# Writing the first part of split weights on ScalarE instead of by casting DMAs

## What was changed

The casting DMAs are gone. ScalarE casts both pieces of a chunk from the staging buffers, at the part where the splitting of the chunk began before. The matmuls, VectorE's subtraction, the copies of the remainders and SyncE's next staging load all move one part later. One semaphore counts the casts, two for each chunk, in place of one semaphore for each pair of chunks.

```diff
--- before.py
+++ after.py
@@ -250,7 +250,7 @@
         s_gap, s_gexp = sem("s_gap"), sem("s_gexp")
         s_place_ps, s_slot = sem("s_place_ps"), sem("s_slot")
         s_sent = [sem(f"s_sent{n}") for n in range(2)]
-        s_hi = [sem(f"s_hi{n}") for n in range(HI_PAIRS)]
+        s_hi = sem("s_hi")
         s_stage_wide = [sem(f"s_stage_wide{n}") for n in range(STAGES)]
         s_stage_narrow = [sem(f"s_stage_narrow{n}") for n in range(NARROW_STAGES)]
         s_minus = sem("s_minus")
@@ -403,7 +403,7 @@
 
             def round_(i, par, m, pair):
                 for p in range(12):
-                    c = weight_chunk(i, p, 1)
+                    c = weight_chunk(i, p, 2)
                     if c is not None and c + STAGES < WEIGHT_CHUNKS:
                         load_weights(c + STAGES)
                     if p == 0 and i == FIRST_ROUND:
@@ -473,15 +473,6 @@
                 pool.affine_select(out=m[:, :], in_=m[:, :], compare_op=ALU.not_equal, fill=1.0, base=0,
                                    pattern=[[-1, P]], channel_multiplier=1).then_inc(s_start, 1)
             pool.wait_ge(s_start, 3)
-
-            def cast_weights(n):
-                at = n * HI_CHUNKS
-                pool.dma_start(gu_wide[:, :, :].rearrange("p (c a) n -> p c a n", a=2)[:, at:at + HI_CHUNKS, 0, :],
-                               gate_up[at:at + HI_CHUNKS, :, 0:WIDE].rearrange("c p n -> p c n")).then_inc(s_hi[n], 16)
-                pool.dma_start(gu_narrow[:, :, :].rearrange("p (c a) n -> p c a n", a=PARTS)[:, at:at + HI_CHUNKS, 0, :],
-                               gate_up[at:at + HI_CHUNKS, :, WIDE:].rearrange("c p n -> p c n")).then_inc(s_hi[n], 16)
-
-            cast_weights(0)
 
             def root(which, b):
                 pool.wait_ge(s_var[which], b + 1)
@@ -560,8 +551,6 @@
 
             def round_(i, par, m, pair):
                 tiles = runs_tiles(m)
-                if i == 0:
-                    cast_weights(1)
                 if tiles and not (isinstance(m, int) and m == 0):
                     send_back(m - 1, 2)
                 if last_round(i):
@@ -571,15 +560,11 @@
                     root(1, i - 2)
                 if tiles and not (isinstance(m, int) and m == 0):
                     send_back(m - 1, 3)
-                if 1 <= i <= 3:
-                    cast_weights(2 * i + 1)
                 if has(i, 2):
                     root(2, i - 2)
                     pool.wait_ge(s_x1, i - 1)
                     pool.dma_start(out[bass.ds((i - 2) * SEQ, SEQ), :].rearrange("(t p) d -> p t d", p=P),
                                    rows(x1)).then_inc(s_x1_saved, 16)
-                if i <= 2:
-                    cast_weights(2 * i + 2)
                 if has(i, 3) and not last_round(i):
                     dispatch(i - 3, 1 - par)
                 if tiles:
@@ -718,11 +703,18 @@
 
                     c = weight_chunk(i, p, 0)
                     if c is not None:
+                        act.wait_ge(s_stage_narrow[c % NARROW_STAGES], 16 * (c // NARROW_STAGES + 1))
+                        act.activation(gu_narrow[:, PARTS * c, :], stage_narrow[c % NARROW_STAGES], ACT.Copy
+                                       ).then_inc(s_hi, 1)
+                        act.wait_ge(s_stage_wide[c % STAGES], 16 * (c // STAGES + 1))
+                        act.activation(gu_wide[:, 2 * c, :], stage_wide[c % STAGES], ACT.Copy).then_inc(s_hi, 1)
+                    c = weight_chunk(i, p, 1)
+                    if c is not None:
                         act.wait_ge(s_left_ps, c + 1)
                         act.activation(gu_narrow[:, PARTS * c + 1, :], ps_left[:, 0:NARROW], ACT.Copy).then_inc(s_mid, 1)
                         if c > 0:
                             weight_last(c - 1)
-                    if weight_chunk(i, p, 2) == WEIGHT_CHUNKS - 1:
+                    if weight_chunk(i, p, 3) == WEIGHT_CHUNKS - 1:
                         weight_last(WEIGHT_CHUNKS - 1)
                     if runs_tiles(m) and p % 3 == 0:
                         rows_in(GROUP * m + p // 3 + 1)
@@ -957,7 +949,7 @@
                 if c == 0:
                     pe.wait_ge(s_minus, 1)
                 pe.wait_ge(s_stage_narrow[c % NARROW_STAGES], 16 * (c // NARROW_STAGES + 1))
-                pe.wait_ge(s_hi[c // HI_CHUNKS], 32)
+                pe.wait_ge(s_hi, 2 * c + 1)
                 wait(pe, s_mid, c)
                 pe.matmul(ps_left[:, 0:NARROW], identf[:, :], stage_narrow[c % NARROW_STAGES], start=True, stop=False)
                 pe.matmul(ps_left[:, 0:NARROW], minus_narrow[:, :], gu_narrow[:, PARTS * c, :], start=False, stop=True
@@ -981,12 +973,12 @@
                     rows_transposed(0, 0)
                 for p in range(12):
                     n, k = p // 3, p % 3
-                    c = weight_chunk(i, p, 0)
+                    c = weight_chunk(i, p, 1)
                     if c is not None:
                         if c > 0:
                             weight_last(c - 1)
                         weight_left(c)
-                    if weight_chunk(i, p, 2) == WEIGHT_CHUNKS - 1:
+                    if weight_chunk(i, p, 3) == WEIGHT_CHUNKS - 1:
                         weight_last(WEIGHT_CHUNKS - 1)
                     if not tiles:
                         attention_part(i, par, p)
@@ -1396,10 +1388,10 @@
                         logits_in(i, link3)
 
 
-                    c = weight_chunk(i, p, 0)
+                    c = weight_chunk(i, p, 1)
                     if c is not None:
                         dve.wait_ge(s_stage_wide[c % STAGES], 16 * (c // STAGES + 1))
-                        dve.wait_ge(s_hi[c // HI_CHUNKS], 32)
+                        dve.wait_ge(s_hi, 2 * c + 2)
                         dve.tensor_tensor(gu_wide[:, 2 * c + 1, :], stage_wide[c % STAGES],
                                           gu_wide[:, 2 * c, :].bitcast(fp32), ALU.subtract).then_inc(s_lo, 1)
                     if tiles:
```

## The computation

```python
x = L0_attn_base                                   # (16, 256, 256) bf16
x = x + _layernorm(attn(_layernorm(x), Wq, bq, Wk, bk, Wv, bv, Wo, bo))
# the expert layer, on the normalised x:
logits = xf @ router_w.T
top_v, top_i = jax.lax.top_k(logits, 2)
g = jnp.einsum('th,efh->etf', xf, gate_w)
u = jnp.einsum('th,efh->etf', xf, up_w)
y = jnp.einsum('etf,ehf->eth', jax.nn.silu(g) * u, down_w)
out = jnp.einsum('te,eth->th', combine, y)
```

## Baseline

| | |
|---|---|
| median of 3 runs | 726.47 us (723.2 to 728.23) |
| profiled execution, its own time | 725.83 us |
| its span | 724.0 us |
| TensorE matmul busy | 590.5 us (82%) |
| VectorE busy | 419.4 us (58%) |
| ScalarE busy | 381.9 us (53%) |
| GpSimd busy | 285.4 us (39%) |

### Its profile

One profiled execution on the slowest core, in us unless ns is written; L12 is line 12 of the kernel. 1 busy time (PEld: TensorE's weight loads), 2 busy tenths in 40 slices (PEclk: granted clock), 3 DMA queues, 4 the chain that ended last, 5 costly groups with the idle time before them and its releaser, 6 DMA issues. The chain is left out here.

```text
span 724.0 us, 14545 instructions
## 1 busy us (share of the span) xinstructions
PE 590.5 (82%) x3454; PEld 423.7 (59%) x3454; DVE 419.4 (58%) x1988; ACT 381.9 (53%) x1091; POOL 285.4 (39%) x354
## 2 busy tenths in 40 slices
PE   2557444599999999999999999999889999999300
PEld 1334323377777777777777776677557777677200
DVE  1688869687676867767687776755412221221080
ACT  3454435375675657567565756646534444444171
POOL 5133323343535435353543535345462222222171
PEclk9887878699999999999999999999999999999755
DMA  8987871446656666666666666656666666666496
GB/s 238 309 260 219 245 276 56 114 121 158 144 150 149 159 151 150 153 148 150 146 159 152 154 142 138 166 134 168 134 149 153 149 146 151 145 148 152 111 282 123
DMA packets 82496, 118.58 MB, mean 164 GB/s; under 512 B 9824, under 2 KB 45792, under 8 KB 82416
## 3 DMA queue, kind: packets, MB, share of 16 engines
q1 hardware_dynamic: 60000, 85.24, 39.8%
q0 software_dynamic: 22416, 32.40, 24.9%
HBM read 92.16 MB, written 26.88 MB: 164 GB/s over the span
## 5 line engine op out<-in xcount | busy, mean ns | idle before, releaser
L813 PE MATMUL bank<-arena 128*128 128x256 f32 (+1 forms) x852 | 237.7, 394 | 0.9 <-ACT arena L644 0.9
L1316 DVE TENSOR_TENSOR arena<-arena,bank 128x256 f32<-128x256 f32 (+1 forms) x213 | 82.2, 387 | 162.4 <-ACT arena L632 160.6
L793 PE MATMUL bank<-gu_wide,xT_buf 128*128 x568 | 169.6, 420 | 1.1 <-ACT xT_buf L638 0.6
L632 ACT ACTIVATE arena<-bank 128x256 f32<-128x256 f32 (+1 forms) x213 | 77.5, 364 | 162.8 <-PE bank L793 162.6
L813 PEld LDWEIGHTS bank<-arena 128*128 128x128 f32 (+1 forms) x852 | 139.6, 190 | 35.3 <-issue 25.6
L547 POOL DMA_INDIRECT expert_sum<-y_buf,meta x71 | 112.2, 1580 | 18.4 <-issue 10.7
L793 PEld LDWEIGHTS bank<-gu_wide,xT_buf 128*128 128x128 f32 x568 | 97.0, 190 | 36.8 <-issue 24.3
L488 POOL TENSOR_TENSOR ln_std<-ln_var,half 128x2 bf16<-128x2 bf16 x48 | 39.6, 825 | 179.5 <-DVE ln_var L1042 94.1
L524 POOL TENSOR_TENSOR pace<-half 128x1 bf16<-128x1 bf16 x87 | 17.4, 200 | 192.4 <-ACT y_buf L653 147.5
L801 PE MATMUL bank<-identf,arena 128*128 128x128 f32 (+1 forms) x426 | 81.9, 274 | 8.6 <-DVE arena L1316 8.6
L801 PEld LDWEIGHTS bank<-identf,arena 128*128 128x128 f32 (+1 forms) x426 | 56.1, 135 | 35.9 <-DVE arena L1316 13.6
(11 more groups left out here) (194 smaller groups left out, 898.5 us busy)
## 6 DMA issues: line engine op xcount, KB each, us to landing
arena<-in_down_dram SPq DMA_DIRECT2D x213, 256.0 KB, 2.9
gu_wide<-in_gate_up_dram POOLq DMA_DIRECT2D x8, 1024.0 KB, 7.2
arena<-in_gate_up_dram SPq DMA_DIRECT2D x16, 512.0 KB, 5.3
tile_rows<-dispatched SPq DMA_DIRECT2D x71, 65.0 KB, 2.2
work<-in_base_dram SPq DMA_DIRECT2D x32, 128.0 KB, 2.7
out_dram<-work POOLq DMA_DIRECT2D x16, 256.0 KB
expert_sum<-y_buf SPq DMA_DIRECT2D x16, 256.0 KB, 4.3
gu_narrow<-expert_sum SPq DMA_DIRECT2D x8, 512.0 KB, 7.3
```

The costliest lines, as they stand in the source:

```text
L632: act.activation(gated[k], ps_gu[k][:, 0:w], ACT.Silu).then_inc(s_gated, 1)
L793: last = pe.matmul(ps_gu[k][:, 0:w], x[:, n % 2, q // parts], weights.rearrange("p a n -> p (a n)"), start=(q == 0), stop=(q == CHUNKS * p ...
L813: last = pe.matmul(ps_out, hT[0:size, K % 2, q, :], down_w[0:size, K % DOWN_SLOTS, q * DIM:(q + 1) * DIM], start=(k == 0 and q == 0), stop ...
L1316: dve.tensor_tensor(gated[k], gated[k], ps_gu[k][:, w:2 * w], ALU.mult).then_inc(s_h, 1)
```

## Expected

VectorE was taken to set the pace before the expert tiles, in the first 126 us, TensorE from the first tile on. 726.5 - 8 - 2 + 3 = 719.5, called 719 us for possibly shorter later load waits; range 711 to 728.

## On the chip

Change in run time: -0.42%.

The changed kernel takes 723.03 us (median of 20 runs, 720.34 to 727.45) against 726.64 us before (20 runs). The ratio is 0.9958, with a 95% interval of 0.9941 to 0.9976: 3.6 us faster where 7.5 were forecast, and inside the 1% band.

A forecast was written before the change was run, and what follows sets the result against it.

The forecast's parts named there:

- the likelier band: Whole kernel: faster by over 1%, given a chance of 0.50, against 0.40 for within 1% and 0.10 for slower.
- The start: Before round 1: without casting traffic, bias near 7 us and second batch's rows near 15; round 1 begins about 8 us earlier.
- The later wait for a staged chunk: VectorE's 1.96 us wait until 37.42 us: the staged chunk should arrive in time, for another 2 us gained.
- The price of a cast: Sixteen added pairs on ScalarE: narrow about 0.46 us, wide about 1.06, a pair about 1.5, 24 us in all.
- What of it reaches the end: VectorE's subtraction and TensorE's remainder wait for ScalarE's casts: a tenth to a fifth of the added work, 3 us lost.

## Review

### Why the prediction was half right

The forecast was 719 us, a gain of 7.5; the kernel took 723.0 against 726.6 us, a gain of 3.6. The range of 711 to 728 held it, but the gain is less than half of the forecast, and the likelier band, faster by over 1%, missed. The main cause of the outcome is two things of opposite sign. The casting DMAs' traffic had delayed the first round by 8.1 us, and that came back in full. Then 5.3 us of it were lost again, mostly because TensorE and VectorE wait for casts that ScalarE does behind other work, above all for one pair behind its exponential and query projection. With all casts put one part earlier, and the same work on ScalarE, the kernel took 718.5 us.

- **The start: right, and right in size.** It was said that the bias would be there near 7 us and round 1 would begin 8 us earlier. ScalarE used the bias at 7.34 instead of 13.00 us, and VectorE's subtraction of the mean from the new batch's rows, which marks the beginning of a round, moved from 25.88 to 17.75. With the first six casting transfers, all that the kernel before issues in its first 25 us, put back as traffic for which nothing early waits, round 1 began at 24.33 and the kernel took 733.1 us. So it is competition among transfers, for 6.6 us of the 8.1; the other 1.5 were not traced. Part of it lies ahead of the landing: SyncE issued the second batch's rows at 7.78 us without the casting transfers, at 10.06 with the six put back and at 10.69 before. The casting transfers were issued by GpSimd and still held up those issued by SyncE. That fits the Trainium skill, "DMA: Bandwidth & Descriptors", section "Issuing engines are not separate DMA queues": transfers of all issuing engines run on the same 16 DMA engines and interleave there. This case's trace agrees, with the bias at 13.00 us beside the casting transfers and at 7.34 without them.
- **The later wait for a staged chunk: the wait went, the gain did not come.** VectorE's 1.96 us wait for staged weights in round 1 was to give 2 us. The wait is gone, but in the same round VectorE waited 3.95 us for a cast, and the round took 18.1 us where it had taken 16.8. A gain shows only where the casts hold nobody up: rounds 1 to 3 take 57.1 us when neither engine waits for them and 57.3 with all casts one part earlier, 3.0 and 2.8 less than before the change. How much of that the freed DMA time gives was not separated.
- **The price of a cast: right.** 1.06 and 0.46 us were put down for a pair; it measured 1.06 and 0.50, 24.8 us for sixteen. The Trainium skill, "ScalarE: Activation LUTs", section "What ACT_TABLE_LOAD costs", has 186 ns + 0.833 ns a column for such an instruction with immediate scale and bias; an estimate by that page is 1.04 us for 1024 columns and 0.48 for 352. The measured means of 1055 and 496 ns agree.
- **What of it reaches the end: this is the step that failed.** A tenth to a fifth of the added work, 3 us, was a share guessed, with the added work called idle time for the most part; ScalarE's idle time was ample in total, as it was busy 9.93 of 18 us. The sum of the forecast has a gain of 8 + 2 and a loss of 3; the first tile began 2.9 us earlier, so the loss, counted against that gain of 10, was 7.1 us. Idle time was not the measure. When neither VectorE nor TensorE waited for the casts, but ScalarE still did every one at its place, the first expert tile began 6.6 us earlier than in the changed kernel, and the whole took 718.4 us. So the waits are worth 6.6 us at the first tile and 4.7 in the total, where 3 were put down. No run left the casts out, so a small cost of the occupancy itself is not excluded. What cost was the order. In part 4 of round 1 ScalarE stands idle for 2.33 us, then works through 1.06 us of exponential, 0.58 of copying and 0.91 of bias additions, and the casts come last, while VectorE has nothing else left in front of its subtraction. Moving this single pair of casts ahead of the exponential shortened round 1 from 18.1 to 14.7 us, began the first tile 3.7 us earlier and brought the kernel to 720.8 us.
- **TensorE's share of that wait.** With only VectorE freed from waiting the first tile began at 130.56 us, not at 128.08 as with both freed; the totals, 720.0 and 718.4 us, are not clear of each other. The remainder matmul, waiting for the narrow cast, held up the softmax transposes behind it, and VectorE then waited 3.33 us for these. Two engines wait for the same late casts, so freeing one of them gives back a part, 4.1 of the 6.6 us at the first tile.
- **The move by one part was not priced at all.** In round 4 VectorE waits for the residual's rows, 5.8 us before and 7.3 after the change. A 1.22 us subtraction that used to be done ahead of that wait now comes behind it. The two kernels with the subtraction at its old part (and with it the matmuls, the copies and the staging loads) had a round 4 of 28.3 and 28.8 us, the six others 30.0 to 30.8. That the subtraction costs some 1.5 us is read from the rounds only; no run moved it alone. With all steps one part earlier the kernel took 718.4 us, no less than the 718.5 with only the casts moved, because rounds 1 to 3 were 1.5 us longer there.

### What to carry to other kernels

When work moves onto an engine that has idle time, don't price it by the share of idle time; look at each place of insertion, at what stands in front of it on that engine and at who uses the result next. Here one insertion of sixteen, behind an exponential, made about half of the loss, and one part earlier, where ScalarE stood idle, VectorE no longer waited for it. And a step that is done in the shadow of another wait stops being free once it is moved to the far side of that wait, so a uniform shift of a pipeline "by one" has to be checked at every long wait.

### What was not expected of the hardware

- The traffic of bulk transfers holds up a tiny one as long as a big one. The key bias, 0.5 KB, took 9.1 us from issue to landing beside the casting transfers, 7.7 with six of these transfers put back as traffic, and 3.5 without. The staged weight loads of 512 KB in the first 30 us took 9.6, 6.1 and 3.6 us (medians).
- With the traffic put back in the first rounds, the kernel took about 4 us longer after the first tile as well, where no such transfer was left. One profile shows it (589.5 against 585.5 us), and the total of 733.1 us agrees. But the profile of the kernel with all casts one part earlier has 591.3 us in that stretch without such traffic, so it may be no effect of the traffic; the cause stays open.
